# Last phase's opening: the second group's gates in two halves around the turn of the first group's rows, and an early tanh table load

## What was changed

Three engines' lists are rewritten at the opening. `tanhs`, `low_gate` and `gates` take a list of halves.

```diff
-            def tanhs(j):
+            def tanhs(j, parts=range(2)):
...
-                for kc in range(2):
+                for kc in parts:
...
             norm_of("gate", 1)
+            act.wait_ge(s["bias_ready"], 1)
+            nc.scalar.activation(tanh_early[:], half_bias[:, 0, :], ACT.Tanh)
             take_gate(1)
             norm_of("ffn", 0)
+            tanhs(1, [0])
             take_ffn(0)
-            tanhs(1)
+            tanhs(1, [1])
...
             stats_of("ffn", 0)
+            low_gate(1, [0])
+            shift_of("ffn", 0)
+            low_gate(1, [1])
             select_pooled(1)
-            shift_of("ffn", 0)
-            low_gate(1)
             low_ffn(0)
...
             turn("gate", 1)
+            gates(1, [0])
             turn("ffn", 0)
-            gates(1)
+            gates(1, [1])
```

More of the change, by code:

```diff
@@ L1775, in gate_and_ffn @@
         half_bias = sb("half_bias", [P, 2, 2])
+        tanh_early = sb("tanh_early", [P, 2])
         a_param = sb("a_param", [P, 2])
@@ L2084, in shift_of, with low_gate @@
                     .then_inc(norm[k]["shifted"], 1)
-            def low_gate(j):
-                for kc in range(2):
+            def low_gate(j, parts=range(2)):
+                for kc in parts:
                     dve.wait_ge(s["gate_all_taken"], 2 * j + kc + 1)
@@ L2276, in turn_back, with gates @@
                         last.then_inc(s["turned_back"], 1)
-            def gates(j):
-                for kc in range(2):
+            def gates(j, parts=range(2)):
+                for kc in parts:
                     n = number["gate", j, kc]
```

## The program it belongs to

```python
def _L1_xattn_ref(x, h, w_input, b_input, w_a, b_a, a_param):
    gate_x = jax.nn.sigmoid(block_diag_linear(x, w_input, b_input))
    gate_a = jax.nn.sigmoid(block_diag_linear(x, w_a, b_a))
    log_a = -8.0 * jax.nn.softplus(a_param) * gate_a
    a = jnp.exp(log_a)
    gated_x = x * gate_x
    normalized_x = gated_x * sqrt_bound_derivative(1.0 - jnp.exp(2.0 * log_a))
    h_pooled = self_att_pool(h, NUM_HEADS)
    return a * h_pooled + normalized_x

def _L1_ffn_ref(x, W1, W2, W3):
    hidden = jax.nn.silu(x @ W1.T) * (x @ W3.T)
    return fwht(hidden) @ W2.T
...
x = x + jnp.tanh(g_xattn[1]) * _L1_xattn_ref(_layernorm(x), ctx_2048, ...)
x = x + jnp.tanh(g_ffn[1]) * _L1_ffn_ref(_layernorm(x), ...)
```

## The kernel as it stood

| | |
|---|---|
| median of 3 runs | 1402.24 us (1401.1 to 1403.94) |
| the profiled execution | 1403.49 us |
| its span | 1401.8 us, 1.7 less than its time |
| TensorE busy | 1324.8 us, 95% of the span |
| VectorE, ScalarE, GpSimd busy | 922.6, 757.6 and 682.3 us |

### One profiled run, no edit

How to read it: one execution, slowest core, us unless ns; L and a number is a source line. 1 busy time by engine, 2 the same in 40 slices (tenths; PEclk the granted TensorE clock), 3 DMA queues, 4 the chain that set the end, 5 groups by cost and what they waited for, 6 DMA issues and landing times. The chain is left out here.

```text
span 1401.8 us, 31672 instructions
## 1 busy us (share of the span) xinstructions
PE 1324.8 (95%) x9954; PEld 1010.8 (72%) x9955; DVE 922.6 (66%) x1689; ACT 757.6 (54%) x1461; POOL 682.3 (49%) x853
## 2 busy tenths in 40 slices
PE   4899999999999789999999999999977999999998
PEld 3555555555555368888888888888876788888887
DVE  7799999999998278777554333333335676666553
ACT  0477777777777654432343333333326667666642
POOL 7677777777773148443667223310035554445210
PEclk9999999999999889999999999999976999999999
DMA  3222222222221123113743233241131111111000
GB/s 105 80 83 85 75 84 82 88 83 76 84 72 51 38 76 106 61 50 112 242 161 113 83 97 97 67 142 52 46 91 49 31 39 32 37 46 46 1 16 31
DMA packets 85890, 105.53 MB, mean 75 GB/s; under 512 B 11248, under 2 KB 76144, under 8 KB 85424
## 3 DMA queue, kind: packets, MB, share of 16 engines
q1 hardware_dynamic: 75344, 70.38, 15.8%
q0 software_dynamic: 10464, 34.09, 7.7%
HBM read 53.05 MB, written 23.99 MB: 55 GB/s over the span
## 5 line engine op out<-in xcount | busy, mean ns | idle before, releaser
L515 ACT ACTIVATE e_t<-st_ps 128x512 f32<-128x512 f32 x512 | 278.3, 597 | 103.6 <-PE st_ps L603 100.2
L432 DVE TENSOR_REDUCE row_max<-s_ps 128x4 f32<-128x1024 f32 x256 | 311.4, 1218 | 21.1 <-PE s_ps L608 19.1
L630 PE MATMUL o_ps<-e_t,v_st 128*32 128x256 f32 x2048 | 167.3, 400 | 0.0
L603 PE MATMUL st_ps<-q_st,k_st 32*128 32x256 f32 x1024 | 160.0, 333 | 5.8 <-DMA q_st<-m_rows 3.3
L608 PE MATMUL s_ps<-k_st,q_st 32*128 32x256 f32 x1024 | 157.5, 341 | 5.2 <-DVE row_max L432 3.6
L603 PEld LDWEIGHTS st_ps<-q_st,k_st 32*128 32x128 f32 x1024 | 105.8, 186 | 55.6 <-issue 40.3
L1863 POOL DMA_INDIRECT gathered_tail<-sorted_results,result_at x64 | 70.7, 1104 | 125.0 <-POOLq L2398 106.9
L1520 DVE TENSOR_TENSOR h_all_moe<-silu_moe,u_ps_moe 128x512 f32<-128x512 f32 x71 | 48.8, 687 | 107.5 <-PE u_ps_moe L1699 107.5
L1730 PE MATMUL y_ps_moe<-w_all_moe,xt_hi_moe 128*128 x568 | 112.1, 282 | 1.9 <-DVE xt_lo_moe L1514 1.9
L2129 DVE TENSOR_TENSOR h_all_tail<-silu_tail,u_ps_tail 128x512 f32<-128x512 f32 x64 | 43.8, 685 | 100.7 <-ACT silu_tail L1978 50.3
L608 PEld LDWEIGHTS s_ps<-k_st,q_st 32*128 32x128 f32 x1024 | 103.9, 192 | 7.2 <-DVE row_max L432 4.7
(11 more groups left out here) (346 smaller groups left out, 3597.4 us busy)
## 6 DMA issues: line engine op xcount, KB each, us to landing
k_st<-k_part SPq DMA_DIRECT2D x96, 128.0 KB, 2.1
q_st<-q_part SPq DMA_DIRECT2D x96, 128.0 KB
stage_first<-in_experts POOLq DMA_DIRECT2D x21, 512.0 KB
rows_in_moe<-sorted_rows SPq DMA_DIRECT2D x71, 128.0 KB, 2.1
sorted_results<-y_sb_moe SPq DMA_DIRECT2D x71, 128.0 KB, 1.7
c_in<-in_ctx SPq DMA_DIRECT2D x32, 128.0 KB, 2.2
x_sb<-in_x SPq DMA_DIRECT2D x32, 128.0 KB, 2.1
xn_moe<-in_ctx SPq DMA_DIRECT2D x8, 512.0 KB, 4.5
```

The costliest lines, as they stand in the source:

```text
L432: nc.vector.tensor_reduce(out, s_ps[p % 2][:], AX_X, ALU.max).then_inc(s["max_taken"], 1)
L515: nc.scalar.activation(e_t[t % 4][:, b, :, :], st_ps[:, b, :, :], ACT.Exp, scale=float(DH) ** -0.5)\
L603: last = nc.tensor.matmul(out, w, moving, start=True, stop=True)
L630: last = nc.tensor.matmul(o_ps[32 * j:32 * j + 32, :], values[:, at:at + 32], e_t[(2 * u + j // 2) % 4][:, j % 2, half_, :], start=(half_ ...
```

## Forecast, written ahead of the run

TensorE was taken as the bound from 1125 us on, ScalarE's chain to the silu load as the opening's path. Gain 3.8 - 0.3 = 3.5 us against 1402.24 gives 1398.7; range 1397.1 to 1401.2.

## Timing with the edit

Run time stayed within half a per cent, down by 0.28%.

The changed kernel takes 1399.31 us (median of 21 runs) against 1402.34 before; the ratio is 0.9972, with a 95% interval of 0.9964 to 0.998. That is faster by 0.28%, or 2.8 to 5.0 us by the interval. The forecast was 1398.7 and a gain of 3.5.

The account below looks back on a forecast made before the run.

Parts of the forecast that it names:

- The path: Last phase's opening: ScalarE's loads and tanhs up to the silu load are the path; everything of step 0 hangs on it.
- T: Start of ScalarE's silu table load, at 1086.53 us before; the gain is how much earlier it comes.
- The clock: TensorE at the opening: running without a stop from 1075.53, its clock rises at 1079.1 to 1079.8; gain 3.8 us.
- the likelier of the two cases: TensorE's clock rises early, so the second half of the gates runs at the high level; gain 3.8, not 2.5.
- The port: VectorE's z_lo may delay GpSimd's rstd_of("ffn", 0) by 0 to 0.5 us; taken as a loss of 0.3.
- The table load: ScalarE's tanh load moves behind norm_of("gate", 1) into a 5.99 us wait; worth 1.28 us on the path.
- The load plus two tanhs: On ScalarE, without an earlier clock, the silu load comes 2.46 us earlier: 1.28 + 1.17.
- the late clock: Rival: TensorE's clock rises where it did before; gain 1.9 to 2.5, chance 0.27 jointly with a held port.
- The held port: Rival: z_lo delays the rstd by 0.5; gain 1.9 to 2.5 with a late clock, joint chance 0.27.
- Nothing-arrives: Rival: GpSimd's chain in step 0 is tied to its own time, so TensorE waits longer; 1402.2, chance 0.10.
- the dearer switch: Rival: the table load costs ScalarE 1.38 us of drain beyond its row; 1397.3, chance 0.04.
- GpSimd did not hold z_lo: Denies the slower rival: GpSimd keeps the port, z_lo starts near 1077.6; 0.4 slower, 1402.6, chance 0.04.

Follow-up runs that it names:

- e4: Kernel before plus eight matmuls whose result nobody reads, between turn("gate", 1) and turn("ffn", 0); ratio 0.9965.
- e5: Kernel before plus the early tanh table load and eight unread matmuls ahead of turn("ffn", 0), gates in one piece; ratio 0.9975.
- e2: The change without the early tanh table load, gates still in halves; ratio 0.9955 to the kernel before.
- e3: The change with the first half of z_lo taken from t_ps (PSUM) instead of gated; ratio 0.9958 to the kernel before.
- e1: Kernel before plus only the early tanh table load ahead of take_gate(1), gates, tanhs and low parts in one piece; ratio 0.9984.

## Looking back

### Why the prediction was right, point by point

- **The path** (T decides, and all behind it follows): shown by the 34.84 to 34.97 over kernels whose T lies between 10.98 and 15.40.
- **The order at the opening**: z_lo was put 3.65 behind U and came at 3.66; the first gate matmul at 4.40, and came at 4.40. The first tanh was put at 7.36 and came at 7.47, behind the late norm. One step missed, off the path: the second cast was to wait for TensorE and the second low part to end as before (10.4); the casts ran behind the tanhs without a gap, and it ended at 10.68.
- **The clock**: the likelier of the two cases happened, and the mechanism is shown by e4 and e5. The rise was put at 1079.1 to 1079.8, which is 7.97 to 8.67 behind U; it came at 8.88, inside the turn and 0.18 before the second half, so that all of that half ran high. There was some luck in this: in e2, with the same starts on TensorE, the rise came 1.3 earlier, and one as much later than here would by these rows have cost some 0.6 us (an estimate). e4 prices the clock by itself at 1.96 in the kernel before; in the change it is the 1.20 of the second half (2.96 to 1.76) and the 0.18 of the turn, 1.38 where the forecast had 1.3.
- **The port**: mis-sized. The term was taken at 0.3, between bounds of 0 and 0.5; it measured 0.53, the whole of the upper bound and a shade more. The row that spoke against it, an h_lo beside a running rstd, began 0.34 behind the rstd; here z_lo began ahead of it, and the order decides (e3). With 3.8 - 0.53 the sum is 3.27, and the stretch gives 3.29.
- **The table load**: its cover was as stated (4.48 left). But the text put 1.28 of the gain on it. e1 shows that for the kernel before; e2 shows that with the halves in place only 0.31 of it is left. The sum held because it was built on T in the new order, not on adding the parts. "The load plus two tanhs" is right as a difference of two orders, but it is no price of the load: without the load's edit most of it would have come all the same.
- **The rivals**: the late clock did not come. The held port did, but with an early clock, and that gain (3.3) lies within the forecast's own range of 3.0 to 4.1. Nothing-arrives falls by the third column, the dearer switch by e1. GpSimd did not hold z_lo, which started at 3.66 and took its 0.69.

### What to carry to other kernels

Where an engine's clock is low because it waits, ask first whether anything can keep it at work ahead of the path: in the kernel before, eight matmuls without a reader took 1.96 us off the stretch, where the whole change took 3.29. A gain from moving an instruction off the path is worth its row only as long as the next thing behind it is not as late: price edits together, from the new order. And before putting a VectorE operation beside a small GpSimd operation on the path, look which of them starts first; with two SBUF inputs, one can be taken from PSUM instead.

### What the runs showed of the hardware

An rstd of 128x4 on GpSimd takes 1.04 us beside a z_lo that reads PSUM and one SBUF tile, and 1.57 beside the same z_lo with two SBUF tiles that began 0.03 earlier. An h_lo that began while an rstd was running (0.34 behind its start) delayed nothing. A VectorE TENSOR_SCALAR of 128x1024 with one SBUF input that began 0.01 to 0.08 ahead of an rstd made it 1.51 to 1.59; begun 0.03 to 0.17 behind, it left it at 1.04 or 1.05. Behind eight matmuls whose result is never read, a 128x512 gate matmul takes 0.39 instead of 0.63 (e4 and e5). The clock's rise moved by 1.3 us between two executions in which TensorE's list and its starts behind U were the same up to it (e2 and the change).
